# A third product of each group taken apart a second time, masks summed by accumulating transfers, and a reversed second down pass

**Trace summary.** The page is one execution under the profiler, slowest core; times in us unless marked ns, Lnnn a source line. Parts: engine busy times, 40 slices in busy tenths (PEclk is TensorE's granted clock), DMA queues, the critical chain, the costliest instruction groups (busy, mean ns, idle before and its releaser), DMA issues.

```text
span 3591.1 us, 48720 instructions; the slowest of 8 cores (3542.6 to 3591.1 us)
## 1 busy us (share of the span) xinstructions
PE 3496.9 (97%) x18880; PEld 1849.2 (51%) x18880; DVE 2097.0 (58%) x2268; ACT 299.8 (8%) x359; POOL 196.6 (5%) x371
## 2 busy tenths in 40 slices
PE   5999999999999999999999999999999999989998
PEld 3445555555555555555555555555444444434443
DVE  5466766666666676666555576666433333336665
ACT  4100000000000000000000000000000000001111
POOL 1000000000000000000000000000000011110000
PEclk8889999999999999999999999999999999999999
DMA  8556777777777777676566555657576789999997
GB/s 236 101 114 140 148 151 147 156 156 150 145 149 149 150 148 146 148 151 136 105 110 115 109 107 111 132 118 187 123 164 155 190 132 166 155 204 227 247 237 214
DMA packets 133266, 550.47 MB, mean 153 GB/s; under 512 B 16944, under 2 KB 44464, under 8 KB 102960
## 3 DMA queue, kind: packets, MB, share of 16 engines
q0 software_dynamic: 47808, 320.89, 52.1%
q1 hardware_dynamic: 83072, 198.28, 18.2%
q10 hardware_dynamic: 2160, 28.18, 2.5%
HBM read 764.42 MB, written 86.97 MB: 237 GB/s over the span
## 4 chain that ended last, share of the span: by engine, by line
PE 92%; DMA 6%; DVE 1%; issue 1%; ACT 0%; POOL 0%; DVEq 0%; SPq 0%; POOLq 0%; ACTq 0%
PE pr L529 66%; PE prc L561 16%; PE prc L529 9%; DMA wh<-wd 3%; DMA xs<-x 1%; DMA wb<-wm 0%; DMA mkb<-mask 0%; DVE bns L829 0%; ACT xn L698 0%; PE prc L523 0%; ACT xop L708 0%; ACT d L726 0%; DVE wh L884 0%; DVE d L1107 0%; DVE d L1100 0%
## 5 line engine op out<-in xcount | busy, mean ns | idle before, releaser
L529 PE MATMUL pr<-xop,wh 128*128 128x512 f16 x6848 | 1523.9, 382 | 1.4 <-ACT xop L708 1.4
L529 PEld LDWEIGHTS pr<-xop,wh 128*128 128x128 f16 x6848 | 674.1, 98 | 787.7 <-issue 55.5
L529 PE MATMUL pr<-hop,wh 128*128 128x512 bf16 x3440 | 757.6, 381 | 29.9 <-DMA wh<-wd 28.8
L884 DVE TENSOR_TENSOR wh<-wh,wh 128x4096 f16<-128x4096 f16 (+2 forms) x264 | 581.4, 2203 | 64.7 <-DMA wh<-wd 51.5
L529 PEld LDWEIGHTS pr<-hop,wh 128*128 128x128 f16 x3440 | 337.3, 98 | 442.4 <-issue 42.2
L529 PE MATMUL prc<-hop,wh 128*128 128x512 bf16 x1376 | 304.8, 379 | 0.0
L529 PE MATMUL pr<-xop,wb 128*128 128x512 f16 x1280 | 281.9, 379 | 0.1
L561 PE MATMUL prc<-xop,wh 128*128 128x256 f16 x1968 | 242.7, 273 | 0.2 <-DVE u L975 0.2
L529 PEld LDWEIGHTS prc<-hop,wh 128*128 128x128 f16 x1376 | 134.7, 98 | 162.3
L561 PEld LDWEIGHTS prc<-xop,wh 128*128 128x128 f16 x1968 | 190.7, 98 | 43.2 <-issue 1.0
L1055 DVE TENSOR_REDUCE red<-mkb 128x32 f32<-128x1024 int32 x128 | 152.7, 1214 | 91.4 <-DMA mkb<-mask 91.4
(11 more groups left out here) (112 smaller groups left out, 2212.0 us busy)
## 6 DMA issues: line engine op xcount, KB each, us to landing
wh<-wgu POOLq DMA_DIRECT2D x172, 1024.0 KB, 10.0
mkb<-mask SPq DMA_DIRECT2D x128, 512.0 KB, 7.0
wh<-wd POOLq DMA_DIRECT2D x64, 896.0 KB, 9.8
wb<-wm POOLq DMA_DIRECT2D x32, 1024.0 KB, 10.2
wh<-wd POOLq DMA_DIRECT2D x32, 960.0 KB, 12.9
hT<-hx SPq DMA_DIRECT2D x43, 640.0 KB, 7.5
hop<-hT ACTq DMA_DIRECT2D x10, 1792.0 KB, 18.0
xs<-x SPq DMA_DIRECT2D x16, 1024.0 KB, 30.5
```

What stands on the lines that cost most here:

```text
L529: ins = te.matmul(ps[:, m * 512:(m + 1) * 512], w[:, (m * kt + k) * 128:(m * kt + k + 1) * 128], x[:, k * 512:(k + 1) * 512], start=(first ...
L884: ve.tensor_tensor(dst[:, 0:kt * 256], a[:, 0:kt * 256], b[:, 0:kt * 256], op).then_inc(s, 1)
```

**Old kernel.**

- median of 3 executions: 3776.54 us (3601.19 to 3840.43)
- the profiled execution's own time: 3592.71 us
- its span, slowest core: 3591.1 us (cores: 3542.6 to 3591.1)
- TensorE (PE) busy: 3496.9 us, 97%
- VectorE (DVE) busy: 2097.0 us, 58%
- ScalarE (ACT) busy: 299.8 us, 8%
- chain that ended last: PE 92%, DMA 6%, DVE 1%, issue 1%
- DMA queue of the weights (q0): 320.89 MB, 52.1% of 16 engines
- DMA queue q1 (mask, x, outputs): 198.28 MB, 18.2%
- DVE sum of two weight blocks, 128x4096: 2203 ns mean
- DVE addition of a PSUM tile, 128x1024 f32: 1218 ns
- DVE additions of second-level pieces, 128x512 and 128x256: 687 and 421 ns
- part<-d accumulating DMA, 512 KB: median 9.1 us from issue to landing

**Task.**

```python
xn = _layernorm(x, axis=-1)                                   # x: (4, 2048, 4096) f32
block_mask = mask.reshape(128, 32, 128, 32).sum(axis=(1, 3)) > 0
s = einsum('bsk,nk->bsn', xn, weight * repeat(block_mask))    # weight 4096 x 4096
g = einsum('th,ih->ti', xn, w_gate) * s_gate                  # w_gate, w_up: 11008 x 4096 int32
u = einsum('th,ih->ti', xn, w_up) * s_up
h = silu(g) * u
out = einsum('ti,hi->th', h, w_down) * s_down                 # w_down: 4096 x 11008 int32
x = x + s * silu(out)
```

**Patch.**

- Product order in a group: S4 B22 moves ahead of A22 T4, which is now last. S2 T2 is taken apart a second time too, so three of seven products of groups 2 to 50 run as quarter pieces. The last piece of A22 T4 runs inside the next group's first product.
- The buffers for the silu of the gate and for C22 move partly into PSUM (`pB`, `c22a`); the h store is split in two.
- The mask's 32 rows of each block row are added in memory by 128 transfers on the weights' queue (124 of them accumulating), four in each of groups 2 to 33. VectorE then sums 8 pieces of 128 x 512 in groups 36 and 37.
- The second down pass goes through its output groups in reverse; the outputs of the last group of a pass stay in SBUF and are added to the first of the next (`kept_add`).

```diff
-    return (n - N_DN0) % 8
+    g = (n - N_DN0) % 8
+    return 7 - g if dpass(n) == 1 else g
+
+
+def dfirst(n):
+    return (n - N_DN0) % 8 == 0
...
-        ("S1", "T1"), ("A22", "T4"), ("S4", "B22"))
-P1, P6, P2, P7, P5, P4, P3 = range(7)
+        ("S1", "T1"), ("S4", "B22"), ("A22", "T4"))
+P1, P6, P2, P7, P5, P3, P4 = range(7)
+DEEP = (P6, P7, P4)
+OUTS = (0, 1, 3, 2)
...
+        c22b = at("c22b", AC + 8192, 512, F32)
+        hy = c22b[:, :].bitcast(BF16)
+        hx = at("hx", AC + 10240, 1536, BF16)
+        mkb = [at(f"mkb{i}", AC + 13312 + 2048 * i, 512, F32) for i in range(2)]
+        me = [at(f"me{i}", AC + 13312 + 2048 * i, 512, I32) for i in range(2)]
+        so = [at(f"so{i}", AC + o, 1024, BF16) for i, o in enumerate((8192, 13312, 8192, 10240))]
...
+        KEPT = (N_DN0 + 7, N_DN0 + 15)
+        PLAIN = [n for n in range(N_DN0, NG) if n - 1 in KEPT[:1] or dpass(n) != 1 and n not in KEPT]
 
...
+                def mask_sum(k):
+
+                    r, c = k // 4, k % 4
+                    if k >= 128:
+                        return
+                    src = bass.AP(d_mask.tensor, r * D + c * 1024, [[32 * D, 128], [1, 1024]])
+                    dst = d_ma[:, c * 1024:(c + 1) * 1024]
+                    if r == 0:
+                        gp.dma_start(dst, src).then_inc(ma_st[c], 16)
+                    else:
+                        gp.wait_ge(ma_st[c], 16 * r)
+                        gp.dma_start(dst, src, accum_op=ALU.add).then_inc(ma_st[c], 16)
+
                 for n in range(2, NG):
                     m = n - 1
-                    dm = dpass(m) if kind(m) == "dn" else -1
-                    dl = dpass(m - 1) if kind(m - 1) == "dn" else -1
+                    added = lambda k: KEPT[0] + 1 < k < KEPT[1]
 
                     gp.wait_ge(v_s2, m)
                     gp.wait_ge(v_s3, m)
                     gp.wait_ge(pt, pt_at(m, P1))
+                    if deep(m):
+                        gp.wait_ge(pq, 4 * dno(m, P6) + 4)
                     w_load(n, "A21")
-                    if dl == 1:
-                        o_add(m - 1, 3)
+                    mask_sum(4 * (n - 2) + 0)
+                    if added(m - 1):
+                        o_add(m - 1, 2)
 
                     gp.wait_ge(v_s4, m)
                     gp.wait_ge(pt, pt_at(m, P2))
                     w_load(n, "A22")
-                    if dm == 1:
+                    mask_sum(4 * (n - 2) + 1)
+                    if added(m):
                         o_add(m, 0)
...
+                    if q == P6:
+                        a21 = wslot(n, "A11")[:, 0:1024]
...
-                    product(pA, wslot(n, "A11"), operand("B11"), kt, True)
-
-                    te.wait_ge(v_s2, n)
-                    if n == 1:
-                        te.wait_ge(v_t, 3)
-                        te.wait_ge(v_ha, 1)
-                    else:
-                        te.wait_ge(v_12, n - 1)
-                    product(pB, wslot(n, "S2"), operand("T2"), kt, True)
+                    w, x = wslot(n, "A11"), operand("B11")
+                    half(pA, w, x, kt, True, 0)
+                    if deep(n - 1):
+                        quarter_end(n - 1, P4)
+                    half(pA, w, x, kt, True, 1).then_inc(pt, 1)
+
+                    if deep(n):
+                        quarters(n, P6)
+                    else:
+                        te.wait_ge(v_s2, n)
+                        if n == 1:
+                            te.wait_ge(v_t, 3)
+                            te.wait_ge(v_ha, 1)
+                        else:
+                            te.wait_ge(v_12, n - 1)
+                        product(pB, wslot(n, "S2"), operand("T2"), kt, True)
 
                     if kd == "mk":
                         te.wait_ge(v_m12, n - N_MK0 + 1)
                     else:
                         te.wait_ge(w_ld[ROLE[n]["A12"]], WLD[(n, "A12")])
                     te.wait_ge(a_p1, n)
-                    product(pA, wslot(n, "A12"), operand("B21"), kt, False)
+                    w, x = wslot(n, "A12"), operand("B21")
+                    half(pA, w, x, kt, False, 0)
+                    if deep(n):
+                        quarter_end(n, P6)
+                    half(pA, w, x, kt, False, 1).then_inc(pt, 1)
 
                     if deep(n):
                         quarters(n, P7)
...
                     if kd == "gu":
+                        sc.wait_ge(v_12, n)
+                        silu_cols(u2, u2, sgc, 2 * n, a_12)
                         sc.wait_ge(pt, pt_at(n, P2))
-                        sc.wait_ge(v_hb, n)
-                        silu_cols(sl, pA, sgc, 2 * n, a_11)
+                        silu_cols(pB, pA, sgc, 2 * n, a_11)
                     elif kd == "mk":
                         sc.wait_ge(pt, pt_at(n, P2))
                         if n == N_MK0:
-                            sc.wait_ge(v_hb, n)
+                            sc.wait_ge(h_sa, 16 * n)
                         else:
                             sc.wait_ge(s_st[2], 16 * (n - N_MK0))
                         sc.copy(so[0][:, :], pA).then_inc(a_11, 1)
...
-                    ve.wait_ge(pt, pt_at(n, P6))
+                    if deep(n):
+                        ve.wait_ge(pq, 4 * dno(n, P6) + 2)
+                        ve.wait_ge(v_q3, dno(n, P6) + 1)
+                        ve.wait_ge(v_q4, dno(n, P6) + 1)
+                    else:
+                        ve.wait_ge(pt, pt_at(n, P6))
                     w_sum(wslot(n, "S2"), wslot(n, "A12"), wslot(n, "S2"), ALU.subtract,
                           ktn(n), v_s4)
...
+                def mask_reds(n, i):
+                    if not 36 <= n <= 37 or i >= 4:
+                        return
+                    i += 4 * (n - 36)
                     ve.wait_ge(mk_ld[i % 2], 16 * (i // 2 + 1))
...
+                def kept_add(n):
+
+                    ve.wait_ge(v_u3, n)
+                    ve.wait_ge(v_22, n - 1)
+                    ve.wait_ge(v_21, n - 1)
+                    ve.wait_ge(v_12, n - 1)
+                    u, v = u2_of(n), u2_of(n - 1)
+                    ve.tensor_tensor(d22[:, :], d22[:, :], du3[:, :], ALU.add).then_inc(v_k, 1)
+                    ve.tensor_tensor(d21[:, :], d21[:, :], du3[:, :], ALU.add).then_inc(v_k, 1)
+                    ve.tensor_tensor(u[:, :], u[:, :], v[:, :], ALU.add).then_inc(v_k, 1)
...
+                    if deep(n - 1):
+                        o21 = so[2] if pk == "mk" else u3
+                        e3(n - 1, P4, u3)
+                        if pk == "mk":
+                            ve.wait_ge(s_st[0], 16 * (n - N_MK0))
+                        e4(n - 1, P4, o21)
+                        s2(n)
+                        if deep(n):
+                            q1(n, P6)
+                        e5(n - 1, P4, o21, v_21)
+                        if deep(n):
+                            q2(n, P6)
+                    elif n >= 2:
+                        s2(n)
+                        c21_add(n - 1)
+                        if deep(n):
+                            q1(n, P6)
+                            q2(n, P6)
                         if pp == 2:
+                            ve.wait_ge(v_21, n - 1)
+                            part_add(n - 1, 2)
+                    if n >= 2 and pk == "gu":
+                        h_a(n - 1, 0)
+                        h_a(n - 1, 1)
+                        if n == 2:
+                            token_quarters("T4", P4, 8)
+                        h_diff(n - 1)
+                    if kd == "mk" or n == N_DN0:
                         s3(n)
+                    if n - 1 in TURNS:
+                        tx(n - 1, "T4")
                     if pp == 2:
+                        finish(n - 1, 2)
 
                     if deep(n):
+                        q3(n, P6)
                         mask_reds(n, 0)
+                        e1(n, P6, u2)
+                        if kd == "mk":
+                            mask_mul(n, "A12", v_m12)
+                        e2(n, P6, u2)
+                        q4(n, P6)
+                        e3(n, P6, u2)
+                        e4(n, P6, u2)
                         mask_reds(n, 1)
+                        s4(n)
                         q1(n, P7)
+                        e5(n, P6, u2, v_u2)
+                        q2(n, P7)
+                        q3(n, P7)
                         mask_reds(n, 2)
```

More of the change, by code:

```diff
@@ L69, in dno @@
 def dno(n, q):
-    return 2 * (n - 2) + (1 if q == P4 else 0)
+    return 3 * (n - 2) + DEEP.index(q)
 BLOCKS = ("A11", "A21", "A22", "A12")
@@ L140, in build_nc @@
         mk_ld = [sem("mk_ld0"), sem("mk_ld1")]
-        mb_st, me_ld = sem("mb_st"), [sem("me_ld0"), sem("me_ld1"), sem("me_ld2")]
+        ma_st = [sem(f"ma_st{i}") for i in range(4)]
+        mb_st, me_ld = sem("mb_st"), [sem("me_ld0"), sem("me_ld1")]
         pt, tt_s, pt_h, pq, p5 = sem("pt"), sem("tt"), sem("pt_h"), sem("pq"), sem("p5")
@@ L213, in build_nc @@
```

(207 more changed lines are left out.)

382 lines of the change are left out of this document (163 added, 219 removed).

**After the run.** Slower: a run takes 3.8% more time than it did.

The change made the kernel slower: 1.0376 times before, 95% interval 1.0231 to 1.0522. The executions that the comparison rests on took 3722 to 3760 us, against 3597 and 3601 us of before; the prediction was 3551 us.

What follows compares the result with a forecast made beforehand. The prediction took TensorE as the bound, busy 3496.9 of 3591.1 us. From the profiled 3592.7 us, minus 39 (third product), minus 8 (down groups), plus 5 (stalls) gave 3551 us, range 3520 to 3725 us.

Steps and rivals of the forecast that it cites:

- land a little later: Gate/up groups: with mask transfers in the weights' queue, weights were expected slightly later, with some short stalls, 5 us in all.
- 5 us in all: Cost term for short stalls, as one step in each group had only about 1 us to spare: plus 5 us.
- a DMA share, 0.89 expected: Gate/up groups: accumulating mask transfers in the weights' queue were to raise the DMA share from 0.72 to about 0.89.
- only about 1 us: Slack counted in each group for S3, the C12 addition and two activations before the next A11 product.
- strongest counter-case: A11 queued behind a mask transfer, 4 us late; next group's first product waits 3 us in 32 groups; about 3650 us.
- The cost of an addition in memory: Four accumulating transfers per 42.3 us group had raised the DMA share from 0.68 to 0.87; applied to gate/up groups.
- The gain of the third second-level product: One more product per group in pieces, 6.09 instead of 6.90 us: 0.8 us in 49 groups, minus 39 us.
- The gain in the down groups: Fewer stores at the turns and the last block's load released one product earlier: an estimated minus 8 us.
- VectorE's load: Loses mask sums, 4.8 us a group, gains additions, about 4 us: no new bound, but its order tightens.

**Why the prediction was wrong.**

**The main cause.** The changed kernel takes 1.0376 times as long because one weight load in each gate/up group, A11 of the next group, lands too late for the sum S3 = A11 - A21. The change moved S3 on VectorE ahead of two additions that TensorE needs (C12 and the first addition of the last product, A22 T4). In the group shown A11 takes 19.7 us from issue to landing and has 10.4: the mask transfers that add in memory are issued in the weights' queue between the loads. On core 0 this is 186.1 us of waits for that first addition, and half clock behind them. With those transfers left out the same kernel takes 0.9925 of before, and A11 lands in 10.7 us. With all of them kept, moving one in four behind A11 and S3 behind the additions gives 1.0046.

**The failed step.** The prediction let weights "land a little later" and gave "5 us in all" for stalls. That term measured 152 us of idle in 300 to 1600 us alone. It rested on a DMA share, 0.89 expected. A share under 1 says that the loads get through, not when one of them lands; it came out at only 0.82, with all those waits. To price the term, one had to put the issues of a group in a line (A22, a mask transfer, A11) against the moment at which S3 would come up. The prediction had the slack about right, "only about 1 us": without the transfers VectorE stood 28.6 us in 28 groups before the C12 addition, waiting for TensorE. It took the lateness as nearly nothing, and it was 8.8 us (19.5 against 10.7 in the median).

Its strongest counter-case did name this path, with A11 "4 us late" and 3 us of wait in each of 32 groups, 3650 us. The lateness was too small by half, and the wait came elsewhere: not at the next group's first product, but at the last product of the same group, for the addition behind C12. There TensorE stood for 6.6 us in the mean of 23 waits and up to 8.4.

It also had no term for the clock. Against the kernel without the transfers, 7059 instead of 8352 matmuls ran in 1300 us, a deficit of 15.5% or 201 us. 152 of it is waiting. The other 49 or so is matmuls at the lower clock (mean granted 0.94), as far as such counts go; 24 tails of about 2 us each, as read behind one 6.26 us wait, give nearly the same.

**The cost of an addition in memory** was mis-sized too. The rise of the DMA share in the second down pass, 0.68 to 0.87, was read as 2.0 us of 16 engines more than a plain transfer, for transfers that start in SBUF. For the mask, from memory to memory, it is 2.9 us: 4.8 with the addition and 1.9 without. With four in each of 32 groups the engines were 0.98 busy once the order let TensorE run on.

**The gain of the third second-level product**, 39 us, was right in the groups. A group went from 46.76 to 45.96 us with the mask transfers left out, and 49 groups give 39 us. The whole kernel without them took 0.9925 of before, about 27 us less; no run shows where the other 12 us went. That the gain is there in the changed kernel too, under the waits, is argued from the pieces, which take the same time outside the half clock.

**The gain in the down groups**, 8 us, did not come. The waits for down weights on core 0 went from 23.0 to 4.0 us, but 8.7 us of waits for DVE are new. From the first to the last matmul on h it took 1062.0 us before and 1059.5 after on core 0, 1072.3 and 1064.5 on core 2, 1057.9 and 1062.6 on core 3: no clear gain.

**VectorE's load** was judged rightly: no new bound. It was busy 736 us of the 1300 in which TensorE was idle 152; what failed was its order.

**What to carry to other kernels.**

When an engine with a fixed order gets an instruction that waits for a load, ask what stands behind it in that order, and count from the load's issue, behind everything queued ahead of it, to that instruction; a DMA share could not answer this here. Background transfers did least harm here spread out and behind the load with the least slack (1.0109), more as a block of four (1.0232). And a wait of a few microseconds on TensorE cost more than its length, about 2 us more, as the clock fell with it.

**What the runs showed of the hardware.**

- A 512 KB transfer from memory to memory with a cast took 1.9 us of 16 engines as a copy and 4.8 us with the addition. Both are worked out from the share of the weights' queue over 1000 us, with 6.1 us for each 1 MB load.
- A load is held up by what is queued ahead of it, the load's own size aside: with one addition fewer ahead, A11 landed in 14.4 us rather than 19.5, and with none in 10.7. The Trainium skill, page "DMA: Bandwidth & Descriptors", section "Queues, rings and completion order", says in its paragraph on the queues of SyncE and ScalarE that on each DMA engine descriptors are consumed in ring order. These landings, from GpSimd's queue, fit the same order.
- The Trainium skill, page "DMA: Bandwidth & Descriptors", section "Rules for kernel authors", sends transfers that cast or accumulate to GpSimd. Here loads and mask transfers all came from there; no run here tried another engine.
- Behind a 6.26 us wait TensorE was granted 0.54, and eight matmuls of 256 columns took 1.86 us rather than 1.04. Behind another wait, of 2.04 us, eight such matmuls took up to 1.91 us. With one transfer moved behind A11 and S3 later, 58 waits of at most 0.9 us in 300 to 1600 us left the mean clock at 1.00.
- The Trainium skill, page "TensorE: Matmul & The Clock Gate", section "Part 1: The HAM clock gate (the "warmup" mystery)", gives 1.2 GHz for an engine that has been idle. The trace agrees, with 0.54 of 2.4 GHz behind the 6.26 us wait.
